# Quarters of the weights in attention1, placed between the transposes and the exponential of a unit

## The chip, the cores and the metric

One program runs on the 8 cores of a Trainium2 chip. The cores exchange nothing; each computes the outputs of its own 64 rows (2 batches, 4 quarters of 256 rows) and, for the attention of the first blocks, everything that these need. The metric is device microseconds of the slowest core for one execution.

## What is computed

Eight blocks in a row, each of the form `x = x + block(layernorm(x))`, on `x` of 2 x 256 x 512 with a context of 2 x 512 x 512, float32. The change touches the third, called attention1 here:

```python
def _L1_xattn_ref(latents, context, Wq, Wk, Wv, Wo):
    # HIDDEN = 512, N_HEADS = 32, HEAD_DIM = 128, N_KV_HEADS = 4, N_GROUPS = 8
    hidden_states = jnp.concatenate([context, latents], axis=1)
    q = (latents @ Wq).reshape(b, q_len, N_KV_HEADS, N_GROUPS, HEAD_DIM)
    k = (hidden_states @ Wk).reshape(b, kv_len, N_KV_HEADS, HEAD_DIM)
    v = (hidden_states @ Wv).reshape(b, kv_len, N_KV_HEADS, HEAD_DIM)
    scale = 1.0 / math.sqrt(HEAD_DIM)
    scores = jnp.einsum('bqhgd,bkhd->bhgqk', q, k) * scale
    attn = jax.nn.softmax(scores.astype(jnp.float32), axis=-1).astype(q.dtype)
    out = jnp.einsum('bhgqk,bkhd->bqhgd', attn, v)
    out = out.reshape(b, q_len, N_HEADS * HEAD_DIM)
    return out @ Wo
```

Ahead of it are a quantised product with the context and a gated feed-forward block; behind it a block of 8 experts, a second attention with 8 key heads, a second feed-forward block, a cross attention and a router.

## The kernel before, in words

Every function `*_steps` writes out a list of steps by hand, and the list is the order of the program. Each engine (TensorE = PE, ScalarE = ACT, VectorE = DVE, GpSimd = POOL, SyncE = SP, which issues the loads) walks the same list in its own loop, emits its share of each step and keeps count of the semaphores. No scheduler moves anything; an engine runs its instructions in the order of the list and runs ahead of the others as far as its waits let it.

Products are exact to float32 by splitting an operand into a high part (fp32r) and a low part, the remainder; `mm3` (L718, L719, L720) does high x high, high x low and low x high.

attention1 has 64 units, one for each of 32 heads and each of 2 tiles of 128 rows, in 8 groups of 8 units; unit `u` has group `j = u // 8` and place `r = u % 8`. The steps of a unit:

- `S` (scores): PE makes 128 x 768 scores in one of two pairs of banks, and waits first for the exponential that reads the pair's old contents. DVE takes the negated maximum, `nbias` (L1396).
- `X` (exponential): ACT, L1196, 128 x 768 into `prob`, with the row sums in `rsum`; it waits for `nbias`.
- `R`: DVE takes the reciprocal of the sums (L1408), POOL scales `prob` by it (L1617).
- `T` (transposes): PE transposes `prob` in two halves of three 128 x 128 blocks (L911), each into one of two banks `T`; ACT copies the high part `PT_hi` (L1203), DVE takes the low part `PT_lo` (L1250), which frees the bank.

Turn `u` of the loop has `S` of unit `u + 2`, `T` of unit `u`, `X` of unit `u + 2`, then the product of this turn, then a part of the weights, then `R` of unit `u + 2`. The text calls the turn itself unit `u`; so in unit 19 stand S 21, T 19, X 21 and R 21. The products by place `r`: 0 `PV` of four heads' rows (probabilities by values, 18 products of 512 columns), 1 and 2 output products `Wo` (6 of 512 columns), 3 `q` (queries of the next group, 24 of 256 columns), 4 none, 5 `PV`, 6 `q` and `Wo`, 7 `Wo`. Groups 3 and 5 also have a key product `K` at places 2 and 4. The last group has no `q`, so none at places 3 and 4. The first group has `V` and `K` products at places 0, 1 and 4, none at 2. Each product has a high copy on ACT (`QX_hi` L1182, `OX_hi` L1208) and a low part on DVE (`QX_lo` L1379, `OX_lo` L1250), or an addition to X on DVE (L1426), and these stand in the list at the product's place.

The weights come in loads of 128 x 2048 (`W`, L676 on SP, which waits until the low parts of the buffer's last contents are done), alternately query weights into buffer A (at place 6) and output weights into buffer B (at place 2). A load is split in `n` parts: `HI` is ACT's copy of `raw` to `w_hi` (L1121), `LO` the remainder, of which POOL takes 0.625 (L1563) and DVE 0.375 (L1374). In a quarter, 512 columns, that is 320 and 192. `HI` waits for the load, and for all products that stand ahead of it in the list, since they may read the buffer's old contents:

```python
if c.any("g_full"):
    act.wait_ge(sem("g_full"), c.at("g_full"))
```

A product that reads the buffer waits for all low parts of the load. One part is taken from `pieces` in each unit, at its end, just ahead of `R`. The first load of A is split in halves (units 0 and 1), all others in quarters.

Of the kernel before, what the change touches and what calls it, by code (L numbers as in the profile page):

```python
# [30 lines left out]
B, SQ, D = 2, 256, 512  # L31
# [28 lines left out]
def tiles_of(block):  # L60

    return TT if block <= 4 else 1
# [69 lines left out]
def split(load, n=1):  # L132
    return [(k, load, i, n) for i in range(n) for k in ("HI", "LO")]
# [89 lines left out]
def followed(block, jobs):  # L223

    out = []
    for tt in range(tiles_of(block)):
        out += [*jobs[tt], ("bn", block, tt)]
    return out + [("xn", block, tt) for tt in range(tiles_of(block))]


def turned(block):
    return [("xnT", tt) for tt in range(tiles_of(block))]
# [30 lines left out]
def attention1_steps():  # L263


    units = 8 * GROUPS
    per_kv = units // KV_HEADS[2]

    def brought(load, n):

        parts = split(load, n)
        return [[("W", load), *parts[0:2]], *[parts[i:i + 2] for i in range(2, 2 * n, 2)]]

    out = [("begin",), ("V", 0, 0), ("V", 1, 0), *turned(2), ("V", 2, 0), ("K", 0, 1), ("q", 0, 0), ("V", 3, 0), ("W", ("B", "w_o2", 0)),
           ("S", 0), ("S", 1), ("X", 0), ("R", 0), ("X", 1), ("R", 1), ("V", CT, 0), ("q", 0, 1)]
    out_parts = split(("B", "w_o2", 0), 4)
    pieces = [*brought(("A", "w_q2", 1), 2), *[out_parts[i:i + 2] for i in range(0, 8, 2)]]
    beside = {0: [("V", CT + 1, 0)], 1: [("K", 1, 0)], 4: [("K", 1, 1)]}
    for u in range(units - 2):
        j, r = divmod(u, 8)  # L280
        more = j + 1 < GROUPS
        out += [("S", u + 2), ("T", u), ("X", u + 2)]
        if r == 0 and j:
            out += [("PV", 2 * j - 1)]
        if r == 1 and j:
            out += [("Wo", 2)]
        if r == 2 and j:
            out += [("Wo", 3)]
        if r == 3 and more:
            out += [("q", j + 1, 0)]  # L290
        if u % per_kv in (per_kv - 6, per_kv - 4) and per_kv < u < units - per_kv:
            out += [("K", u // per_kv + 1, (u % per_kv - per_kv + 6) // 2)]
        out += beside.get(u, [])
        if r == 5:
            out += [("PV", 2 * j)]
        if r == 6:
            out += [*([("q", j + 1, 1)] if more else []), ("Wo", 0)]
        if r == 7:
            out += [("Wo", 1)]

        if r == 2 and j:
            pieces = brought(("B", "w_o2", j), 4)
        if r == 6 and j + 2 < GROUPS:
            pieces = brought(("A", "w_q2", j + 2), 4)
        if r == 6 and j + 2 == GROUPS:
            pieces = brought(("A", "w_ex", 0), 4)
        out += [*(pieces.pop(0) if pieces else []), ("R", u + 2)]

    return out + [("W", ("B", "w_ex", 1)), ("W", ("A", "w_ex", 2)), ("T", units - 2), ("Wo", 0), ("T", units - 1), ("Wo", 1), ("PV", 2 * GROUPS - 1),
                  *followed(3, [[("Wo", 2)], [("Wo", 3)]])]  # L310
# [102 lines left out]
def blocks_of_steps(blocks):  # L413
    return [start_steps(), ffn_steps(), attention1_steps(), experts_steps(), attention2_steps(), ffn2_steps(),
            cross_steps(), router_steps()][:blocks]
# [1297 lines left out]
```

## Time and profile before

| | us |
|---|---|
| median of 2 runs (725.04 to 726.0) | 725.52 |
| profiled execution | 727.66 |
| span of its slowest core (core 7) | 725.9 |
| spans of the eight cores | 714.9 to 725.9 |
| attention1 on core 7, about | 109 to 400 |

The page shows one execution on its slowest core. It lists for each engine the busy time, then the groups of instructions by source line, with the time that the engine stood idle just before them and what released it; the other views list waits, the busy time in chosen stretches, and the instructions in order of time. A line such as L1250 can be that of a helper, so tiles tell the use: `PT_lo` is the low part of the transposed probabilities, `w_B_lo` that of buffer B.

### The profile page before, as it was taken

The page shows a single profiled execution, that of the slowest core. Times are in us where ns is not written, and L with a number is a line of the kernel's source. Part 1 is how long each engine was busy: PE and PEld are TensorE (multiplying, and loading weights), DVE is VectorE, ACT ScalarE, POOL GpSimd, SP SyncE. Part 2 cuts the span into 40 slices and gives each one's busy share as a digit, 9 for nine tenths or more (in the row PEclk, how much of TensorE's full clock was granted, in tenths as well). Part 3 has the DMA queues.
Part 4 walks back from the last instruction along what each step waited for, and adds up shares of the span by engine and source line. Part 5 has one row for each costly group of instructions (what it writes and reads, how often), then busy time and mean ns, then how long its engine had stood idle before and what let it go on. Part 6 is the DMA issues. An engine that isn't in the chain of part 4 may idle for free.

```text
span 725.9 us, 10136 instructions; the slowest of 8 cores (714.9 to 725.9 us)
## 1 busy us (share of the span) xinstructions
PE 660.3 (91%) x3771; PEld 555.2 (76%) x3771; DVE 442.5 (61%) x803; ACT 340.7 (47%) x742; POOL 268.4 (37%) x240
## 2 busy tenths in 40 slices
PE   3799899999999999999998799998999999899874
PEld 1687687988888988898876577887988889669452
DVE  5567645676776777677774488524444448668403
ACT  3454526665665666566663144535666437210000
POOL 3397704443443344434452267203333327300000
PEclk9799999999999999999999899999999999899975
DMA  7444410212111111111103155106333564787500
GB/s 218 146 174 138 181 59 0 79 55 100 60 59 59 59 59 59 59 58 60 59 1 116 58 174 174 59 9 215 125 117 117 175 191 157 217 283 250 194 0 8
DMA packets 15120, 79.49 MB, mean 110 GB/s; under 512 B 2272, under 2 KB 2400, under 8 KB 7904
## 3 DMA queue, kind: packets, MB, share of 16 engines
q1 hardware_dynamic: 15072, 78.84, 32.0%
q8 instruction: 31, 0.51, 0.3%
q14 instruction: 17, 0.14, 0.1%
HBM read 78.70 MB, written 0.13 MB: 109 GB/s over the span
## 4 chain that ended last, share of the span: by engine, by line
PE 73%; DVE 11%; issue 8%; ACT 5%; POOL 1%; DMA 1%; ACTq 0%; POOLq 0%; SPq 0%; DVEq 0%
PE banks L718 18%; PE banks L720 18%; PE banks L719 17%; PE banks L911 6%; PE banks L869 4%; PE banks L1001 3%; PE banks L944 2%; PE banks L1010 1%; DVE w_dn_lo L1374 1%; DVE w_A_lo L1374 1%; ACT w_B_hi L1121 1%; ACT w_A_hi L1121 1%; PE banks L954 1%; PE banks L761 1%; DVE w_B_lo L1374 1%
## 5 line engine op out<-in xcount | busy, mean ns | idle before, releaser
L1563 POOL TENSOR_TENSOR w_B_lo<-raw_B,w_B_hi 128x320 fp32r<-128x320 f32 (+4 forms) x58 | 88.0, 1525 | 78.2 <-ACT w_B_hi L1121 78.1
L1617 POOL TENSOR_SCALAR prob<-prob,rinv 128x768 f32<-128x768 f32 x80 | 72.4, 907 | 89.5 <-DVE rinv L1408 89.5
L1563 POOL TENSOR_TENSOR w_A_lo<-raw_A,w_A_hi 128x320 fp32r<-128x320 f32 (+4 forms) x45 | 62.2, 1386 | 100.5 <-ACT w_A_hi L1121 100.5
L1203 ACT ACTIVATE PT_hi<-banks 128x384 fp32r<-128x384 f32 x160 | 69.6, 488 | 34.0 <-PE banks L911 33.9
L1250 DVE TENSOR_TENSOR PT_lo<-banks,PT_hi 128x384 fp32r<-128x384 f32 x160 | 80.8, 545 | 0.3 <-ACT PT_hi L1203 0.3
L1196 ACT ACTIVATE prob<-banks,nbias 128x768 f32<-128x768 f32 x64 | 57.8, 903 | 39.5 <-DVE nbias L1396 39.4
L911 PE MATMUL banks<-ident,prob 128*128 128x128 f32 x480 | 66.4, 274 | 10.6 <-DVE PT_lo L1250 7.1
L911 PEld LDWEIGHTS banks<-ident,prob 128*128 128x128 f32 x480 | 54.0, 140 | 14.9 <-POOL prob L1617 9.2
L1396 DVE TENSOR_REDUCE nbias<-banks 128x1 f32<-128x768 f32 x64 | 60.1, 941 | 0.0
L718 PE MATMUL banks<-KX_hi,QX_hi 128*128 128x512 f32 (+1 forms) x160 | 55.5, 347 | 0.0
L718 PE MATMUL banks<-H_hi,w_A_hi 128*128 128x256 f32 x176 | 52.4, 298 | 3.0 <-issue 1.5
L720 PE MATMUL banks<-KX_hi,QX_lo 128*128 128x512 f32 (+1 forms) x160 | 54.0, 337 | 0.0
L719 PE MATMUL banks<-KX_lo,QX_hi 128*128 128x512 f32 (+1 forms) x160 | 54.0, 337 | 0.0
L718 PE MATMUL banks<-PT_hi,VX_hi 128*128 128x512 f32 (+1 forms) x144 | 53.2, 370 | 0.0
L720 PE MATMUL banks<-PT_hi,VX_lo 128*128 128x512 f32 (+1 forms) x144 | 51.2, 356 | 0.0
L719 PE MATMUL banks<-PT_lo,VX_hi 128*128 128x512 f32 (+1 forms) x144 | 51.1, 355 | 0.0
L720 PE MATMUL banks<-H_hi,w_A_lo 128*128 128x256 f32 x176 | 50.6, 287 | 0.0
L719 PE MATMUL banks<-H_lo,w_A_hi 128*128 128x256 f32 x176 | 50.5, 287 | 0.0
L1121 ACT ACTIVATE w_B_hi<-raw_B 128x512 fp32r<-128x512 f32 (+2 forms) x58 | 47.1, 830 | 4.6 <-PE banks L720 2.6
L1591 POOL TENSOR_TENSOR rstd<-var,neg_half 128x1 f32<-128x1 f32 x13 | 8.5, 656 | 108.7 <-DVE var L1285 108.7
L1374 DVE TENSOR_TENSOR w_B_lo<-raw_B,w_B_hi 128x192 fp32r<-128x192 f32 (+3 forms) x46 | 38.1, 834 | 13.8 <-ACT w_B_hi L1121 13.1
L1250 DVE TENSOR_TENSOR OX_lo<-banks,OX_hi 128x512 fp32r<-128x512 f32 x16 | 11.1, 692 | 48.7 <-ACT OX_hi L1208 48.7
(265 smaller groups left out, 1674.7 us busy)
## 6 DMA issues: line engine op xcount, KB each, us to landing
raw_B<-in_w_o SPq DMA_DIRECT2D x15, 1024.0 KB, 6.0
raw_A<-in_w_q SPq DMA_DIRECT2D x12, 1024.0 KB, 5.8
scale<-in_scale_w SPq DMA_DIRECT2D x6, 1024.0 KB, 13.7
raw_A<-in_w_ex SPq DMA_DIRECT2D x4, 1024.0 KB, 5.6
raw_B<-in_w_ex SPq DMA_DIRECT2D x4, 1024.0 KB, 5.4
raw_A<-in_w_gu SPq DMA_DIRECT2D x6, 512.0 KB, 3.6
raw_C<-in_w_k SPq DMA_DIRECT2D x3, 1024.0 KB, 8.2
raw_Q<-in_w_q SPq DMA_DIRECT2D x3, 1024.0 KB, 9.8
```

Source lines behind the costliest of these rows:

```text
L718: nc.tensor.matmul(o, a[0], b[0], start=start, stop=False)
L719: nc.tensor.matmul(o, a[0], b[1], start=False, stop=False)
L720: return nc.tensor.matmul(o, a[1], b[0], start=False, stop=stop)
L911: m = nc.tensor.transpose(t[:, m_ * P:m_ * P + P], probs(block, u)[:, kk:kk + P], ident[:, :])
L1121: copy(w[slot][0][:, at:end], raw[slot][:, at:end], ACT.Copy).then_inc(sem("hi_" + slot), 1)
L1196: copy(probs(block, u)[:, :], S[u % 2], ACT.Exp, bias=nbias[:, u % 4:u % 4 + 1], scale=scale, accum_out=rsum[:, u % 4:u % 4 + 1]).then_inc ...
L1203: copy(turned_probs(block, u, 0, half), src, ACT.Copy).then_inc(sem("hi"), 1)
L1250: tt_(dst, src, f32(hi_), ALU.subtract).then_inc(sem(done), 1)
L1374: tt_(w[slot][1][:, at:end], raw[slot][:, at:end], f32(w[slot][0][:, at:end]), ALU.subtract)\
L1396: nc.vector.reduce_max(nbias[:, u % 4:u % 4 + 1], S[u % 2], AX.X, negate=True).then_inc(sem("bias"), 1)
L1563: return nc.gpsimd.tensor_tensor(dst, src, f32(hi_), ALU.subtract)
L1617: nc.gpsimd.tensor_scalar(p[:, :], p[:, :], rinv[:, u % 4:u % 4 + 1], 1.0, ALU.mult, ALU.mult)\
```

## The change

In units 0 to 61 a part of the weights goes ahead of the exponential, behind the transposes, except at places 2 and 6, where the load is issued: there the first quarter stays at the end. The first load of A is split in quarters, and the parts of the first group stand in a table, `first`: for each unit the part at its end, then the one ahead of the exponential. The calls of the other steps are as before, and no product, load or wait is added or taken away other than by the split.

```diff
--- before.py
+++ after.py
@@ -271,15 +271,24 @@
         parts = split(load, n)
         return [[("W", load), *parts[0:2]], *[parts[i:i + 2] for i in range(2, 2 * n, 2)]]
 
+    def early(r):
+        return first[u][1] if u in first else pieces.pop(0) if pieces and r not in (2, 6) else []
+
+    def late(r):
+        return first[u][0] if u in first else pieces.pop(0) if pieces and r in (2, 6) else []
+
     out = [("begin",), ("V", 0, 0), ("V", 1, 0), *turned(2), ("V", 2, 0), ("K", 0, 1), ("q", 0, 0), ("V", 3, 0), ("W", ("B", "w_o2", 0)),
            ("S", 0), ("S", 1), ("X", 0), ("R", 0), ("X", 1), ("R", 1), ("V", CT, 0), ("q", 0, 1)]
-    out_parts = split(("B", "w_o2", 0), 4)
-    pieces = [*brought(("A", "w_q2", 1), 2), *[out_parts[i:i + 2] for i in range(0, 8, 2)]]
+    out_parts = [split(("B", "w_o2", 0), 4)[i:i + 2] for i in range(0, 8, 2)]
+    query_parts = brought(("A", "w_q2", 1), 4)
+    first = {0: (query_parts[0], []), 1: (query_parts[2], query_parts[1]), 2: (out_parts[0], query_parts[3]),
+             3: ([], out_parts[1]), 4: ([], out_parts[2]), 5: ([], out_parts[3])}
+    pieces = []
     beside = {0: [("V", CT + 1, 0)], 1: [("K", 1, 0)], 4: [("K", 1, 1)]}
     for u in range(units - 2):
         j, r = divmod(u, 8)
         more = j + 1 < GROUPS
-        out += [("S", u + 2), ("T", u), ("X", u + 2)]
+        out += [("S", u + 2), ("T", u), *early(r), ("X", u + 2)]
         if r == 0 and j:
             out += [("PV", 2 * j - 1)]
         if r == 1 and j:
@@ -304,7 +313,7 @@
             pieces = brought(("A", "w_q2", j + 2), 4)
         if r == 6 and j + 2 == GROUPS:
             pieces = brought(("A", "w_ex", 0), 4)
-        out += [*(pieces.pop(0) if pieces else []), ("R", u + 2)]
+        out += [*late(r), ("R", u + 2)]
 
     return out + [("W", ("B", "w_ex", 1)), ("W", ("A", "w_ex", 2)), ("T", units - 2), ("Wo", 0), ("T", units - 1), ("Wo", 1), ("PV", 2 * GROUPS - 1),
                   *followed(3, [[("Wo", 2)], [("Wo", 3)]])]
```

DVE in units 18 to 21, before. `w_B_lo` is its share of a quarter, `QX_lo` the low part of the first query product of group 3 in unit 19, the reduction the maximum of a unit's scores:

```order
L1426 TENSOR_TENSOR X<-banks,X 128x512
L1374 TENSOR_TENSOR w_B_lo<-raw_B,w_B_hi 128x192
L1408 RECIPROCAL rinv<-rsum 128x1
L1396 TENSOR_REDUCE nbias<-banks 128x1
L1250 TENSOR_TENSOR PT_lo<-banks,PT_hi 128x3x128 x2
L1379 SCALAR_TENSOR_TENSOR QX_lo<-banks,QX_hi 128x512
L1374 TENSOR_TENSOR w_B_lo<-raw_B,w_B_hi 128x192
L1408 RECIPROCAL rinv<-rsum 128x1
L1396 TENSOR_REDUCE nbias<-banks 128x1
L1250 TENSOR_TENSOR PT_lo<-banks,PT_hi 128x3x128 x2
L1374 TENSOR_TENSOR w_B_lo<-raw_B,w_B_hi 128x192
```

and after:

```order
L1383 TENSOR_TENSOR w_B_lo<-raw_B,w_B_hi 128x192
L1417 RECIPROCAL rinv<-rsum 128x1
L1405 TENSOR_REDUCE nbias<-banks 128x1
L1259 TENSOR_TENSOR PT_lo<-banks,PT_hi 128x3x128 x2
L1383 TENSOR_TENSOR w_B_lo<-raw_B,w_B_hi 128x192
L1388 SCALAR_TENSOR_TENSOR QX_lo<-banks,QX_hi 128x512
L1417 RECIPROCAL rinv<-rsum 128x1
L1405 TENSOR_REDUCE nbias<-banks 128x1
L1259 TENSOR_TENSOR PT_lo<-banks,PT_hi 128x3x128 x2
L1383 TENSOR_TENSOR w_B_lo<-raw_B,w_B_hi 128x192
L1417 RECIPROCAL rinv<-rsum 128x1
```

The low part of the quarter stood behind `QX_lo` and ahead of the reciprocal; now it stands ahead of `QX_lo`, and the next one between the PT low parts and the reciprocal.

POOL in units 0 to 3, before; the rows on `prob` are the scaling:

```order
L1617 TENSOR_SCALAR prob<-prob,rinv 128x768 x2
L1563 TENSOR_TENSOR w_A_lo<-raw_A,w_A_hi 128x640
L1617 TENSOR_SCALAR prob<-prob,rinv 128x768
L1563 TENSOR_TENSOR w_A_lo<-raw_A,w_A_hi 128x640
L1617 TENSOR_SCALAR prob<-prob,rinv 128x768
L1563 TENSOR_TENSOR w_B_lo<-raw_B,w_B_hi 128x320
L1617 TENSOR_SCALAR prob<-prob,rinv 128x768
L1563 TENSOR_TENSOR w_B_lo<-raw_B,w_B_hi 128x320
```

and after:

```order
L1626 TENSOR_SCALAR prob<-prob,rinv 128x768 x2
L1572 TENSOR_TENSOR w_A_lo<-raw_A,w_A_hi 128x320
L1626 TENSOR_SCALAR prob<-prob,rinv 128x768
L1572 TENSOR_TENSOR w_A_lo<-raw_A,w_A_hi 128x320 x2
L1626 TENSOR_SCALAR prob<-prob,rinv 128x768
L1572 TENSOR_TENSOR w_A_lo<-raw_A,w_A_hi 128x320
L1572 TENSOR_TENSOR w_B_lo<-raw_B,w_B_hi 128x320
L1626 TENSOR_SCALAR prob<-prob,rinv 128x768
L1572 TENSOR_TENSOR w_B_lo<-raw_B,w_B_hi 128x320
```

Two low parts of 640 columns have become four of 320, of which the second and the third have no scaling between them, and the first quarters of B follow closer.

ACT in units 60 to 62, before; `OX_hi` is the copy of the last PV but one, in unit 61:

```order
L1196 ACTIVATE prob,rsum<-banks,nbias 128x768
L1121 ACTIVATE w_B_hi<-raw_B 128x512
L1203 ACTIVATE PT_hi<-banks 128x3x128 x2
L1196 ACTIVATE prob,rsum<-banks,nbias 128x768
L1208 ACTIVATE OX_hi<-banks 128x512
L1121 ACTIVATE w_B_hi<-raw_B 128x512
L1203 ACTIVATE PT_hi<-banks 128x3x128 x4
```

and after:

```order
L1205 ACTIVATE prob,rsum<-banks,nbias 128x768
L1212 ACTIVATE PT_hi<-banks 128x3x128 x2
L1130 ACTIVATE w_B_hi<-raw_B 128x512
L1205 ACTIVATE prob,rsum<-banks,nbias 128x768
L1217 ACTIVATE OX_hi<-banks 128x512
L1212 ACTIVATE PT_hi<-banks 128x3x128 x4
L1217 ACTIVATE OX_hi<-banks 128x512
```

The last quarter of B stood behind `OX_hi`; now it stands ahead of the exponential and of `OX_hi`.

## Rows read from the trace of the kernel before

**Rows 1.** Busy time of each engine, with counts, and granted clock (PEclk)

```profile
109.00:398.00 289.00, 277.97 (x1680) 244.74 (x1679) 200.31 (x386) 173.29 (x358) 119.54 (x126) 1.00 0.17 59
```

**Rows 2.** PE waits, 109 to 396 us: total, times, longest

```profile
PE banks L911 <- DVE PT_lo L1250: 4.4, 4, 1.1
```

**Rows 3.** Timeline of PE: start, duration, instruction, idle before it and its releaser

```profile
127.08 0.88 PE L911 MATMUL banks<-ident,prob 128*128 128x128 f32 x6 [1.77 <-POOL prob L1617]
...
203.85 0.92 PE L911 MATMUL banks<-ident,prob 128*128 128x128 f32 x6 [1.10 <-DVE PT_lo L1250]
...
377.39 0.88 PE L911 MATMUL banks<-ident,prob 128*128 128x128 f32 x6 [0.75 <-POOL prob L1617]
...
380.26 0.87 PE L911 MATMUL banks<-ident,prob 128*128 128x128 f32 x6 [0.95 <-POOL prob L1617]
...
387.63 0.50 PE L718 MATMUL banks<-w_B_hi,OX_hi 128*128 128x512 f32 x1 [1.71 <-DVE w_B_lo L1374]
```

**Rows 4.** Timeline of ACT, units 19 to 20

```profile
198.25 0.91 ACT L1196 ACTIVATE prob<-banks,nbias 128x768 f32<-128x768 f32 x1 [0.53 <-DVE nbias L1396]
...
200.03 0.60 ACT L1182 ACTIVATE QX_hi<-banks 128x512 fp32r<-128x512 f32 x1 [0.79 <-PE banks L720]
200.52 0.63 ACT L1121 ACTIVATE w_B_hi<-raw_B 128x512 fp32r<-128x512 f32 x1
```

**Rows 5.** Timeline of DVE in the same units

```profile
200.66 0.69 DVE L1379 SCALAR_TENSOR_TENSOR QX_lo<-banks,QX_hi 128x512 fp32r<-128x512 f32 x1 [1.51 <-ACT QX_hi L1182]
201.27 1.05 DVE L1374 TENSOR_TENSOR w_B_lo<-raw_B,w_B_hi 128x192 fp32r<-128x192 f32 x1
202.24 0.15 DVE L1408 RECIPROCAL rinv<-rsum 128x1 f32<-128x1 f32 x1
202.31 0.93 DVE L1396 TENSOR_REDUCE nbias<-banks 128x1 f32<-128x768 f32 x1
203.17 1.01 DVE L1250 TENSOR_TENSOR PT_lo<-banks,PT_hi 128x384 fp32r<-128x384 f32 x2
```

**Rows 6.** Timeline of POOL in the same units

```profile
201.23 0.87 POOL L1563 TENSOR_TENSOR w_B_lo<-raw_B,w_B_hi 128x320 fp32r<-128x320 f32 x1 [2.33 <-ACT w_B_hi L1121]
202.49 0.91 POOL L1617 TENSOR_SCALAR prob<-prob,rinv 128x768 f32<-128x768 f32 x1 [0.39 <-DVE rinv L1408]
```

**Rows 7.** ACT, POOL (two rows) and DVE ahead of the wait at 127.08

```profile
123.09 1.05 ACT L1121 ACTIVATE w_A_hi<-raw_A 128x1024 fp32r<-128x1024 f32 x1
...
124.22 1.92 POOL L1563 TENSOR_TENSOR w_A_lo<-raw_A,w_A_hi 128x640 fp32r<-128x640 f32 x1 [1.69 <-ACT w_A_hi L1121]
126.12 0.90 POOL L1617 TENSOR_SCALAR prob<-prob,rinv 128x768 f32<-128x768 f32 x1
...
125.57 1.01 DVE L1250 TENSOR_TENSOR PT_lo<-banks,PT_hi 128x384 fp32r<-128x384 f32 x2
```

**Rows 8.** Timeline of ACT: PT copies in a unit without a product

```profile
378.10 0.86 ACT L1203 ACTIVATE PT_hi<-banks 128x384 fp32r<-128x384 f32 x2
```

**Rows 9.** Timeline of DVE: OX low part ahead of the wait at 387.63

```profile
385.93 0.69 DVE L1250 TENSOR_TENSOR OX_lo<-banks,OX_hi 128x512 fp32r<-128x512 f32 x1 [2.63 <-ACT OX_hi L1208]
```

**Rows 10.** Timeline of DVE: maxima of two units, an output product between them

```profile
191.56 0.93 DVE L1396 TENSOR_REDUCE nbias<-banks 128x1 f32<-128x768 f32 x1
...
194.41 0.94 DVE L1396 TENSOR_REDUCE nbias<-banks 128x1 f32<-128x768 f32 x1
```

**Rows 11.** Timeline of PE (transposes of units 18 and 19) and of POOL

```profile
193.22 0.82 PE L911 MATMUL banks<-ident,prob 128*128 128x128 f32 x6
...
196.32 0.81 PE L911 MATMUL banks<-ident,prob 128*128 128x128 f32 x6
...
195.14 0.91 POOL L1617 TENSOR_SCALAR prob<-prob,rinv 128x768 f32<-128x768 f32 x1
```

**Rows 12.** Low parts by tile, A and B, DVE alone: duration in ns, min/median/max

```profile
L1374 DVE TENSOR_TENSOR w_A_lo<-raw_A,w_A_hi x30: 357/359/1052, 119.7 to 372.5; 128x192 fp32r<-128x192 f32 x28, 128x384 fp32r<-128x384 f32 x2
...
L1374 DVE TENSOR_TENSOR w_B_lo<-raw_B,w_B_hi x32: 358/1040/1055, 127.2 to 386.5; 128x192 fp32r<-128x192 f32 x32
```


## The prediction

> **What bounds the kernel now.** The page's busy times come first: TensorE (PE) is the only engine near full over the whole span. The change touches attention1 alone, so the next view is that stretch. Of the 289 us from 109 to 398, PE is busy for 278.0 at a granted clock of 1.00, VectorE (DVE) for 200.3, ScalarE (ACT) for 173.3 and GpSimd (POOL) for 119.5 [rows 1]. All that an order of other engines can give there is what PE idles, 289 - 278.0 = 11.0 us, 1.5% of the span. The waits say where it is: four waits of 1.1 us with the same releaser, the low part of the transposed probabilities [rows 2], and the timeline shows one of them at 203.85, besides 1.77 at 127.08, 0.75 and 0.95 at 377.39 and 380.26, and 1.71 at 387.63 [rows 3]. That is 9.6; the rest, 11.0 - 9.6 = 1.4, stands ahead of the last output product, which follows the last PV through ScalarE and VectorE, and no weights are in that path.
>
> Then each wait is followed back through the three other engines; that gives the terms.
>
> **Term 1, the four waits in the middle.** They stand at the second transposes (T 21 in the case shown) after the first query product of a group, where a unit has no product of its own: groups 1, 2, 4 and 6, as groups 3 and 5 have a key product there. The chain before: ScalarE copies the queries at 200.03, and only then the quarter of the weights, at 200.52, since that step waits for all products issued so far [rows 4]. VectorE, after the low part of the queries, takes the low part of the quarter, 1.05 us from 201.27. The reciprocal, the maximum of the next unit (202.31) and the PT low parts (203.17) queue behind it [rows 5]. The first PT low part frees the bank that PE's transposes at 203.85 want. POOL runs the quarter's other low part, then the scaled probabilities, 202.49 to 203.40 [rows 6]; that too would allow the transposes no earlier than about 203.46.
>
> After the change the quarter stands ahead of unit 21's exponential, over 2 us before the query product ends. Its copy costs 0.62 us and falls into the gap in which ScalarE waits 0.53 us for the maximum, so the exponential moves by about 0.1 us. Its low part on VectorE falls where VectorE waits for the queries (1.51 us idle there); even at 1.05 us it fits. So the reciprocal starts where the low part did, 201.27 for 202.24, and everything behind it is 0.97 us earlier: PT low part 202.20, transposes 202.88. PE is free at 203.85 - 1.10 = 202.75, so the wait falls to 0.13. What is late next is still the PT low part, with POOL's scaling ending at 202.43. Sum: 4 x 0.96 = 3.8 us. Bounds: nothing, and the whole 4 x 1.10 = 4.4.
>
> **Term 2, the first load in quarters.** Before 127.08 the halves cost POOL 1.92 us each (640 columns) and ScalarE 1.05; the scaled probabilities end at 127.02 and PE goes on at 127.08 [rows 3, 7]. A quarter costs 0.62 on ScalarE and 0.87 on POOL [rows 4, 6], up to 0.4 + 1.0 = 1.4 us less in this chain; VectorE's own part, if it keeps POOL's back, takes a little of that: 1.3. The two instructions more on ScalarE (2 x 0.62 - 1.05 = 0.2 us for each half split) lie in its idle time. But the same transposes also want the PT low part, which began at 125.57 and gets no earlier: if VectorE's share finds POOL's already running, it takes 1.05, and the maximum and the PT low part behind it go to 125.7. Its first half then ends at 126.25 and the transposes start at about 126.35, the second half 0.5 later. I take 0.6 us; bounds 0 and 1.3.
>
> **Term 3, the end.** Units 59 and 60 have no product, so the loop of ScalarE and VectorE shows: from T 60 to T 61 it is 2.87 us [rows 3], which is about exponential 0.9, copy of the quarter 0.62, low part and reciprocal 0.4, maximum 0.94. With the copy ahead of the exponential it lies beside the maximum, and the loop is ScalarE's own work, PT copies 0.86 [rows 8] + 0.62 + 0.9 + 0.1 = 2.5, or a little more where the low part is blocked. Two such loops give 2 x 0.37 = 0.7; I take 0.65 of the 0.75 + 0.95; bounds 0 and 1.7. Behind the last PV but one, VectorE's OX low part ends at 385.93 + 0.69 = 386.62 [rows 9], and the output product at 387.63 still waits for the quarter's low part. After the change that quarter is done before PV ends, and about 0.95 us goes; then OX is last. Bounds 0 and 1.7. Term 3: 1.6 us.
>
> **What costs nothing, and what covers it.** 47 of 64 quarters move ahead of an exponential, and with each come its copy (0.62), its low part on VectorE and on POOL. In a unit with an output product, PE takes 193.22 to 196.32 = 3.10 us [rows 11]; the exponential 0.1 us later is covered, as PE's next score product in that bank comes a unit later. No transfer is added. SP's next load into a buffer goes out when its low parts are done, so earlier than now, and its first quarter is wanted where it was. The waits on products by the moved copies are for ones already past, so nothing queues behind them.
>
> **The cover that could fail is VectorE's.** Its own round in a unit with an output product is 191.56 to 194.41, 2.85 us [rows 10] with a low part of 0.36. A low part that starts behind POOL's lasts 1.05 [rows 12]: the round is then 2.85 + 0.69 = 3.54, longer than PE's 3.10. VectorE was mostly ahead with buffer A's quarters, median 0.36 us, and mostly behind with B's, median 1.04 [rows 12]; after the change it comes from the PT low parts at about the moment the copy ends, with A's too, and may lose. Two things take the lag of 0.44: the PV units between, with 18 products of 512 columns to the output product's 6, and unit 2 of each group, whose quarter stays at the end. And POOL's scaled probabilities come earlier, since POOL's low part no longer waits for the output product: they ended at 195.14 + 0.91 = 196.05, 0.27 ahead of the transposes at 196.32 [rows 11], and now need not wait for it, 0.87 us at least. I take nothing for it.
>
> The Trainium skill, page "SBUF — State Buffer", section "Who interferes with whom", says that a VectorE instruction with two SBUF inputs contends with a GpSimd instruction that reads SBUF, and that issue order decides who is blocked for the other's whole length. By that rule the trace's two durations, about 1.05 and 0.36 [rows 12], are one effect, and the trace agrees: VectorE's, started at 201.27 behind POOL's at 201.23, ended at 202.32, just after POOL's 202.10 [rows 5, 6]. The rule speaks against this change, as it makes the longer duration the usual one. With all of it on the path the sum would be the first rival's, 729.2; with the cover of the rows it stays 719.5.
>
> **Sum.** 3.8 + 0.6 + 1.6 = 6.0 us. The sum is made against the profiled execution, 727.66 us with a span of 725.9, and gives 721.6. The median of the runs is 725.52, 2.1 us lower; I take the stalls to be the same in every run, so the prediction is 725.5 - 6.0 = 719.5.
>
> **Rivals.**
> 1. VectorE becomes the bound in the units with an output product. Place: the units at the ends of groups and after PV, two of every group, 14 in all, where a quarter is moved. Price: 0.69 us each if no lag is made up, 9.7 us; 725.5 - 6.0 + 9.7 = 729.2, slower. It decides once VectorE's round is above PE's 3.10. For it: 3.54 above. Against: the PV unit between any two such pairs, and the 0.36 of unit 2. Chance 0.10.
> 2. The wait is replaced. The blocked low part and the exponential behind the copy delay maximum and PT low parts as much as the old order did, and the four waits stay; only the last 0.95 us and the start's 0.6 are gained, 724.0. For it: PE's releaser at 203.85 is the PT low part, not the scaled probabilities. Against: 1.51 us idle on VectorE ahead of QX low. Chance 0.17.
> 3. VectorE mostly gets its share first. Then the waits go nearly whole: 4.4 + 1.3 + 1.7 + 1.7 = 9.1, at 716.4. For it: it was first with most of A's quarters [rows 12]. Against: it arrives later than before. Chance 0.10.
>
> The forecast has 0.63, with 717.5 to 721.5 as its own range. To hold 8 in 10, the range goes from 715.5, which holds rival 3 with a little to spare, to 724.5, which does so for rival 2; rival 1 and the tails stay out. 2% is 14.5 us, about what a measurement of this kernel can tell from no change. PE's idle time there is 11.0 in all, so faster by over 2% would need something not in the profile: 0.01. Slower by over 2% would need rival 1 at twice its price: 0.01. Within 2%: 0.98.
>
> **What would show it.** In the new profile PE's waits from 109 to 396 should be near 3.5 us instead of 9.6: the four at about 0.1 to 0.3, the one of T 3 about 1.2, 387.63's below 0.9. The quarter's copies should stand between PT copies and exponential, and VectorE's low parts should have a mean nearer 1.0 than the mix of before. Wrong would be: a new wait of PE on PT low parts or scaled probabilities in units with an output product; the four waits at 0.8 or more; any change outside attention1.

## The result, and the profile after

| | before | changed |
|---|---|---|
| median, us | 725.80 | 719.31 |
| profiled execution, us | 727.66 | 718.26 |
| its span on core 7, us | 725.9 | 716.5 |

The ratio of the two is 0.9909, with a 95% interval of 0.9895 to 0.9924. That is 6.6 us less (5.5 to 7.6), clear of the noise and within 2%. Two executions of each kernel were several per cent slower, with a lower clock on some cores: the medians take them in, and every ratio here leaves such executions out.

The stretch of attention1, from the busy times of each engine in it (columns as in [rows 1]):

```profile
109.00:392.00 283.00, 278.53 (x1682) 244.95 (x1681) 197.41 (x389) 170.58 (x358) 118.71 (x128) 1.00 0.17 60
```

PE idles 283 - 278.53 = 4.5 us where it idled 11.0 [rows 1]. The waits of PE up to the last but one output product, which answer to [rows 2]:

```profile
PE banks L920 <- DVE PT_lo L1259: 1.5, 2, 1.1
PE banks L727 <- issue: 0.8, 1, 0.8
```

The four waits of 1.1 us are gone from the list, and so is the one on the low part of buffer B. In order of time, answering to [rows 3]:

```profile
125.17 0.92 PE L920 MATMUL banks<-ident,prob 128*128 128x128 f32 x6 [1.11 <-DVE PT_lo L1259]
...
198.02 0.82 PE L920 MATMUL banks<-ident,prob 128*128 128x128 f32 x6
...
200.02 0.92 PE L920 MATMUL banks<-ident,prob 128*128 128x128 f32 x6
...
373.58 0.92 PE L920 MATMUL banks<-ident,prob 128*128 128x128 f32 x6 [0.41 <-DVE PT_lo L1259]
...
380.06 0.47 PE L727 MATMUL banks<-w_B_hi,OX_hi 128*128 128x512 f32 x1 [0.80 <-issue]
```

The transposes of unit 3 still wait, 1.11 for 1.77. Those of unit 21, at 200.02, follow those of unit 20 by 2.00 us; before it was 203.85 - 200.88 = 2.97. The row shows no idle time, as what is left, about 0.13, is hidden by the modelled ends. Unit 61 waits 0.41, unit 60 no longer shows a wait, and the output product at 380.06 waits 0.80. The view names no releaser for it, but the quarter's last low part had ended at 376.73, and OX's low part ended at 379.27 + 0.69 = 379.96 (VectorE's row):

```profile
379.27 0.69 DVE L1259 TENSOR_TENSOR OX_lo<-banks,OX_hi 128x512 fp32r<-128x512 f32 x1 [2.54 <-ACT OX_hi L1217]
```

So it waits for OX. VectorE, ScalarE and POOL around unit 21, which answer to [rows 4 to 6] (start, duration, instruction, idle before it), VectorE first:

```profile
194.64 1.01 DVE L1259 TENSOR_TENSOR PT_lo<-banks,PT_hi 128x384 fp32r<-128x384 f32 x2
195.56 0.99 DVE L1383 TENSOR_TENSOR w_B_lo<-raw_B,w_B_hi 128x192 fp32r<-128x192 f32 x1
197.80 0.69 DVE L1388 SCALAR_TENSOR_TENSOR QX_lo<-banks,QX_hi 128x512 fp32r<-128x512 f32 x1 [1.24 <-ACT QX_hi L1191]
198.41 0.15 DVE L1417 RECIPROCAL rinv<-rsum 128x1 f32<-128x1 f32 x1
198.47 0.94 DVE L1405 TENSOR_REDUCE nbias<-banks 128x1 f32<-128x768 f32 x1
199.33 1.01 DVE L1259 TENSOR_TENSOR PT_lo<-banks,PT_hi 128x384 fp32r<-128x384 f32 x2
```

ScalarE:

```profile
194.74 0.64 ACT L1130 ACTIVATE w_B_hi<-raw_B 128x512 fp32r<-128x512 f32 x1
195.26 0.90 ACT L1205 ACTIVATE prob<-banks,nbias 128x768 f32<-128x768 f32 x1
...
197.17 0.60 ACT L1191 ACTIVATE QX_hi<-banks 128x512 fp32r<-128x512 f32 x1 [0.91 <-PE banks L729]
```

POOL:

```profile
195.46 0.88 POOL L1572 TENSOR_TENSOR w_B_lo<-raw_B,w_B_hi 128x320 fp32r<-128x320 f32 x1
198.66 0.91 POOL L1626 TENSOR_SCALAR prob<-prob,rinv 128x768 f32<-128x768 f32 x1 [2.32 <-DVE rinv L1417]
```

The low part of the quarter, 0.99 us from 195.56, now lies in the time in which VectorE waited for the queries, and 1.24 us of waiting is left behind it. The reciprocal starts right after QX's low part. The copy of the quarter runs 194.74 to 195.38, beside the maximum and the PT low parts; the exponential follows at once.

**A finer measure than the time.** The instructions of PE are the same in the same order, and its granted clock is at its full level (1.00) in the stretch on all eight cores of both kernels, so the distance between the transposes of one unit and those of the unit before, read from the timeline, tells where a kernel gained. These distances mostly agree within 0.02 us from run to run and core to core, with 0.05 to 0.09 at a unit here and there, where the times of two runs differ by 1 us and more. "Unit 13: -0.97" means that its transposes stand 0.97 us closer behind those of unit 12 than before. The changed kernel:

| unit | 3 | 13 | 21 | 37 | 53 | 60 | 61 | 63 | from 0 to 63 |
|---|---|---|---|---|---|---|---|---|---|
| us | -0.67 | -0.98 | -0.97 | -0.98 | -0.96 | -0.62 | -0.27 | -0.92 | -6.34 |

No other unit moves by over 0.04. The other cores agree: from unit 0 to unit 63 the eight took 274.56 to 274.66 us before and 268.15 to 268.31 in the changed kernel. The span of core 7 fell by 9.4. Of the 3.1 us beyond the 6.34, 1.25 lies ahead of unit 0's transposes, which came at 113.24 for 114.49, and the rest behind attention1. The change moves nothing in either part, and the cores of one execution differ there by more than that: ahead of unit 0's transposes they took 111.1 to 114.5 us before and 112.6 to 113.9 after, behind those of unit 63 329.2 to 336.7 before and 329.0 to 334.9 after. The medians, 6.5 apart, agree with 6.3 from attention1 and nothing elsewhere.

### The profile page after: what moved, and what is told of

Read it like the earlier page. It is cut to its first block, busy times and chain, and to the rows that moved or that the text cites. A ratio compares the mean times of both kernels' runs of the same rounds, so it can differ in the third digit from the quotient of the medians.

```text
span 716.5 us, 10144 instructions; the slowest of 8 cores (709.8 to 716.5 us)
## 1 busy us (share of the span) xinstructions
PE 657.6 (92%) x3771; PEld 553.5 (77%) x3771; DVE 440.4 (61%) x805; ACT 339.5 (47%) x744; POOL 268.8 (38%) x242
## 4 chain that ended last, share of the span: by engine, by line
PE 68%; DVE 12%; issue 8%; DMA 5%; ACT 4%; POOL 2%; SPq 0%; ACTq 0%; POOLq 0%; DVEq 0%
PE banks L727 18%; PE banks L729 18%; PE banks L728 18%; PE banks L920 6%; PE banks L878 3%; DMA scale<-in_scale_w 2%; DMA raw_C<-in_w_k 1%; DVE w_dn_lo L1383 1%; DVE w_A_lo L1383 1%; DMA pk<-in_packed_w 1%; PE banks L953 1%; ACT w_B_hi L1130 1%; PE banks L770 1%; POOL w_B_lo L1572 1%; ACT w_C_hi L1130 1%
## 5 line engine op out<-in xcount | busy, mean ns | idle before, releaser
L1383 DVE TENSOR_TENSOR w_B_lo<-raw_B,w_B_hi 128x192 fp32r<-128x192 f32 (+3 forms) x46 | 35.8, 782 | 10.2 <-ACT w_B_hi L1130 9.8
L1130 ACT ACTIVATE w_A_hi<-raw_A 128x512 fp32r<-128x512 f32 (+2 forms) x47 | 36.4, 783 | 9.3 <-PE banks L729 9.3
```

Of the source, the lines that this page charges most:

```text
L1130: copy(w[slot][0][:, at:end], raw[slot][:, at:end], ACT.Copy).then_inc(sem("hi_" + slot), 1)
L1383: tt_(w[slot][1][:, at:end], raw[slot][:, at:end], f32(w[slot][0][:, at:end]), ALU.subtract)\
```

## The experiments

The theory was that of the prediction: each PE wait is the end of a chain through VectorE or POOL in which one quarter stood, in or just behind the last unit with a product. Its main rivals were that VectorE becomes the bound in units with an output product, and that the gain belongs to the spreading as a whole.

### One part of the change alone

e1_first_only: of the changed kernel, only the table of the first group.

```diff
     def early(r):
-        return first[u][1] if u in first else pieces.pop(0) if pieces and r not in (2, 6) else []
+        return first[u][1] if u in first else []

     def late(r):
-        return first[u][0] if u in first else pieces.pop(0) if pieces and r in (2, 6) else []
+        return first[u][0] if u in first else pieces.pop(0) if pieces else []
```

> Only the first group's table and the first load in quarters, every other quarter at the end of its unit as before. My theory: the transposes of unit 3 stand 0.67 us earlier behind those of unit 2 than before, all later distances between transposes are those of before, the four waits of 1.10 and the 1.71 ahead of the output product stay; the time is 0.7 below before. Rival (the gain of a stage belongs to the spreading as a whole): some of the later waits change too, by over 0.2.

Unit 3: -0.67, no other distance changed by over 0.04; -0.69 in all. Its one time, 725.56, was 0.8 under its neighbour's median of 726.36.

e2_place3, e3_places45 and e4_buffer_a are the kernel before with a test in the loop, the places being (3,), (4, 5) and (7, 0, 1), from unit 6 on:

```diff
+    def is_early(u):
+        return u > 5 and u % 8 in (3,)
...
-        out += [("S", u + 2), ("T", u), ("X", u + 2)]
+        out += [("S", u + 2), ("T", u), *(pieces.pop(0) if pieces and is_early(u) else []), ("X", u + 2)]
...
-        out += [*(pieces.pop(0) if pieces else []), ("R", u + 2)]
+        out += [*(pieces.pop(0) if pieces and not is_early(u) else []), ("R", u + 2)]
```

> Only the quarter at place 3 of each group goes ahead of the exponential. My theory: this one quarter holds the four middle waits, so each falls from 1.10 to about 0.13 and the transposes of units 13, 21, 37 and 53 come 0.97 us earlier each, 3.9 in all; unit 61 or 60 of the last group, where this is the quarter of unit 59, gains up to 0.4 more; the wait ahead of the output product stays at about 1.7; time about 721.5 against 725.6. Rival (the quarters of place 4 and 5 are needed too, since they stand between PT low parts and reciprocal): the four waits fall by less than 0.5 each, time above 723.

> Only the quarters at places 4 and 5 go ahead of the exponential. My theory: the four middle waits stay at 1.10; the wait of unit 61's transposes falls by about 0.4, and the last output product comes about 0.95 earlier behind them; in all 1.3 us. Rival: the four waits move too.

> Only the quarters of buffer A at places 7, 0 and 1 go ahead of the exponential. My theory: these 21 quarters free nothing on PE, since PE has an output product or a PV there, so every distance between transposes stays within 0.05 of before and the time within 0.5 us. Rival (VectorE's low part behind the PT low parts lengthens its round to over PE's 3.10): new waits on PT low parts in units 8, 9, 10 of a group, 0.4 us each, and 2 to 6 us more.

| kernel | 3 | 13 | 21 | 37 | 53 | 60 | 61 | 63 | 0 to 63 |
|---|---|---|---|---|---|---|---|---|---|
| e1, first group | -0.67 | | | | | | | | -0.69 |
| e2, place 3 | | -0.97 | -0.96 | -0.98 | -0.97 | | -0.33 | | -4.36 |
| e3, places 4, 5 | | | | | | | | -0.93 | -1.11 |
| e4, places 7, 0, 1 | | | | | | -0.63 | | | -0.74 |
| changed kernel | -0.67 | -0.98 | -0.97 | -0.98 | -0.96 | -0.62 | -0.27 | -0.92 | -6.34 |

An empty cell is within 0.05. Most of these kernels, here and below, have only one time to compare, which says nothing at this size: e3 724.46 and e4 728.46 beside 726.36 before, e5 723.99, e6 726.80 and e7 720.06 beside 727.57, e9 728.28 beside 730.10, e12 727.39 beside 727.08. The distances are read in their stead. e2 came to 723.63 against 726.36, ratio 0.9953 (0.9938 to 0.9968), 3.4 us less (2.3 to 4.5), against 4.1 expected and 4.36 from the distances. The parts add up: 0.69 + 4.36 + 1.11 + 0.74 = 6.90, against 6.34; single units of 0.04 to 0.05 make up most of the difference. The seven quarters of place 3 are the four middle waits, whole. The rival "spreading as a whole" falls.

e4 brought no wait in the units with an output product, and neither does the changed kernel; VectorE's rival is out for these quarters. The waits of PE in e4, in the view that answers to [rows 2]:

```profile
PE banks L914 <- DVE PT_lo L1253: 4.4, 4, 1.1
PE banks L914 <- POOL prob L1620: 2.7, 2, 1.8
PE banks L721 <- DVE w_B_lo L1377: 1.7, 1, 1.7
```

But e4's expectation missed elsewhere. I had said that buffer A's quarters free nothing, and unit 60 came 0.63 earlier; in e3 unit 61 did not move, where I had 0.4. My reading of the last group (term 3) had nearly the right sum, by luck, in partly wrong places.

### What makes unit 60 wait

First guess: the quarter of unit 57, the last of buffer A, as the last moved one ahead of unit 60.

```diff
+    def is_early(u):
+        return u == 57
```

> The kernel before, with one quarter alone, the last of buffer A in unit 57, ahead of the exponential. My theory (the wait of unit 60's transposes is the tail of the loop copy, low part, reciprocal, maximum, exponential that runs from unit 57 on, and one round of it shortened there shortens the wait there): the transposes of unit 60 come 0.63 us earlier behind those of 59, all else within 0.05; 0.6 us less in all. Rival (unit 60's wait belongs to the quarters of units 58 and 59, as I had taken it): no distance changes by over 0.1.

Unit 60: -0.13 only, -0.19 in all. The theory as written fell, and the rival's "no distance by over 0.1" nearly held. The maxima of before from unit 56 on give the better reading. They stand in VectorE's rows:

```profile
368.34 0.69 DVE L1250 TENSOR_TENSOR OX_lo<-banks,OX_hi 128x512 fp32r<-128x512 f32 x1 [3.54 <-ACT OX_hi L1208]
368.94 1.05 DVE L1374 TENSOR_TENSOR w_A_lo<-raw_A,w_A_hi 128x192 fp32r<-128x192 f32 x1
...
369.99 0.93 DVE L1396 TENSOR_REDUCE nbias<-banks 128x1 f32<-128x768 f32 x1
...
372.85 0.94 DVE L1396 TENSOR_REDUCE nbias<-banks 128x1 f32<-128x768 f32 x1
...
375.71 0.94 DVE L1396 TENSOR_REDUCE nbias<-banks 128x1 f32<-128x768 f32 x1
...
378.57 0.94 DVE L1396 TENSOR_REDUCE nbias<-banks 128x1 f32<-128x768 f32 x1
```

They follow each other by 2.86 us from the PV's low part (OX) on. PE's units there are 3.10 long, so it is not PE that paces them but the loop; the low part of 1.05 us behind OX put it late, and it makes up only 0.24 a unit. That lag, and not the units 59 and 60 themselves, is what unit 60 meets.

```diff
+    def is_early(u):
+        return u == 56
```

> The kernel before, with one quarter alone, that of unit 56 behind the PV, ahead of the exponential. My new theory (the low part behind the PV puts VectorE's maxima about 1 us behind PE, and the loop of 2.86 us makes up only 0.24 a unit against PE's 3.10, so the lag is still there where the products end): the transposes of unit 60 come 0.5 to 0.63 us earlier behind those of 59, all else within 0.05. Rival (each of the quarters of units 55 to 57 holds a part of it): 0.1 to 0.3.

Unit 60: -0.79, more than the 0.5 to 0.63 expected, and unit 61 +0.14, as the shorter wait leaves more for the next; 0.65 for the two, and no other unit moved by over 0.04. The first maximum behind OX then starts 0.67 us behind OX's start, where it was 1.65, and the third stands 3.08 behind the second, at PE's pace: the lag is gone. VectorE's rows of e12:

```profile
368.48 0.69 DVE L1253 TENSOR_TENSOR OX_lo<-banks,OX_hi 128x512 fp32r<-128x512 f32 x1 [3.28 <-ACT OX_hi L1211]
...
369.15 0.94 DVE L1399 TENSOR_REDUCE nbias<-banks 128x1 f32<-128x768 f32 x1
...
372.02 0.94 DVE L1399 TENSOR_REDUCE nbias<-banks 128x1 f32<-128x768 f32 x1
...
375.10 0.96 DVE L1399 TENSOR_REDUCE nbias<-banks 128x1 f32<-128x768 f32 x1
...
378.09 0.94 DVE L1399 TENSOR_REDUCE nbias<-banks 128x1 f32<-128x768 f32 x1
```

So unit 60's wait is the case of the four middle ones: a quarter's low part behind a long product, and a unit without a product before the lag is made up. What unit 61 gained, 0.33 in e2, belongs to place 3, the quarter of unit 59.

### How much cover VectorE has

> The changed kernel, with VectorE's low part of every quarter in attention1 done twice, the second behind the first: at least 0.36 + 0.1 us more for each of 64. My theory (VectorE's time is covered wherever PE has a product, and lies in a chain only where a unit has none): the distances between transposes grow by about 0.45 at unit 3 and at units 60 and 61, stay within 0.05 in the four middle places and in all units with an output product; in all 1 to 1.5 us more than the changed kernel. Rival (VectorE's round is the bound, or nearly, in units with an output product): new waits of 0.2 us or more in units 8 to 11 of each group, and 4 us or more in all.

```diff
+                        if block == 2:
+                            chain(tt_(w[slot][1][:, at:end], raw[slot][:, at:end], f32(w[slot][0][:, at:end]), ALU.subtract))
                         tt_(w[slot][1][:, at:end], raw[slot][:, at:end], f32(w[slot][0][:, at:end]), ALU.subtract)\
                             .then_inc(sem("lo_" + slot), 1)
```

Against the changed kernel: unit 3 +0.40, unit 4 +0.42, unit 60 +1.37, unit 61 -0.08, in all +2.08; units 13, 21, 37 and 53 within 0.01 and no unit with an output product at places 7 to 2 changed. Twice the low part in 64 units costs 2.1 us, where 64 times 0.36 alone would be 23. The rival is out: no wait came in its units, and the sum is half of its 4 us. So even in the changed kernel VectorE could take about 0.4 us more in each of those units with PE none the later. My size was low, 1 to 1.5. I had not counted unit 4, whose product ahead (the queries) waits for all low parts of buffer A: the last ended at 127.79, and the first query product began at 127.84. And I had priced unit 60 as one low part, where the lag of several units meets: from unit 56 on VectorE's maxima start at 365.22, 368.98 and 372.81, so 3.76 and 3.83 apart, against PE's 3.10. All this is core 7. On cores 2 and 3 unit 4 is 1.5 us longer still, with the same wait of 1.5 at unit 3, since their clock fell there (see the last section); all other distances agree within 0.1.

The cover shows in VectorE's rows of e5 at places 6 and 7: both low parts are there, VectorE does not wait at all, and the next maximum still starts at PE's pace, 3.12 us after the one before:

```profile
180.12 0.36 DVE L1384 TENSOR_TENSOR w_A_lo<-raw_A,w_A_hi 128x192 fp32r<-128x192 f32 x1
180.51 0.91 DVE L1385 TENSOR_TENSOR w_A_lo<-raw_A,w_A_hi 128x192 fp32r<-128x192 f32 x1
...
181.42 0.93 DVE L1407 TENSOR_REDUCE nbias<-banks 128x1 f32<-128x768 f32 x1
182.27 1.00 DVE L1259 TENSOR_TENSOR PT_lo<-banks,PT_hi 128x384 fp32r<-128x384 f32 x2
183.20 0.36 DVE L1384 TENSOR_TENSOR w_A_lo<-raw_A,w_A_hi 128x192 fp32r<-128x192 f32 x1
183.59 0.36 DVE L1385 TENSOR_TENSOR w_A_lo<-raw_A,w_A_hi 128x192 fp32r<-128x192 f32 x1
...
184.54 0.94 DVE L1407 TENSOR_REDUCE nbias<-banks 128x1 f32<-128x768 f32 x1
```

e7_after_pool_all is the changed kernel with nothing of these low parts on VectorE (in `piece`):

```diff
+    if n > 1 and array_of(load) in ("w_q2", "w_o2"):
+        share = 1
```

> The changed kernel, with all low parts of quarters in attention1 on GpSimd, so that nothing of VectorE's can be blocked by them. My theory (the blocking costs nothing where there is cover): the four middle places stay as in the changed kernel, unit 3's wait falls by about 0.3, and with the last group the change in all is between -0.7 and +0.3 us. Rival (the blocked low parts of 0.7 to 1.05 us still cost time in the changed kernel): 1 us or more less.

In all -6.29 against before, 0.05 from the changed kernel: unit 3 -0.39 and unit 4 +0.62 against it, the four middle ones within 0.01, 60 and 61 +0.22 and -0.38. Without VectorE's share units 3 and 61 come 0.4 sooner each, and with POOL's longer one units 4 and 60 come later; where PE has a product nothing changed. So VectorE's low parts, blocked or not, do cost 0.4 at units 3 and 61, but to give them to POOL gains nothing in all.

e6_before_pool_all is the same edit to the kernel before:

> The kernel before, with all 512 columns of a quarter's low part on GpSimd (about 1.39 us) and none on VectorE. My theory (two chains end nearly together at the middle waits, VectorE's through the low part to the PT low part, and GpSimd's through the low part to the scaled probabilities at 203.40): with VectorE's share gone the wait hangs on GpSimd, low part 201.23 to 202.62, scaling to 203.53, transposes at 203.6; each of the four falls by about 0.25 only, 1.0 in all. Rival (VectorE's low part alone makes the wait): the four fall to about 0.1 each, 3.9 us in all.

Units 13, 21, 37 and 53: -0.41, -0.39, -0.41 and -0.39, and the units behind them -0.06 to -0.08, so 0.47 a place. Unit 3 +0.45, where POOL now had 1024 columns of each half, unit 60 +0.26, 61 -0.43, 63 +0.19, and unit 4 +1.55; in all +0.15. The 1.55 at unit 4 is no chain of waits. PE waited 2.23 us ahead of unit 3's transposes, and then its granted clock was 0.50 for some 3 us, on all eight cores (rows in the last section); at the full clock the sum would be about -1.4. The rival's 0.97 a place is out: without VectorE's low part the wait hangs on POOL's scaling, as the expectation had it. PE's waits from 150 to 230 us:

```profile
PE banks L913 <- POOL prob L1619: 1.4, 2, 0.7
```

The size expected was 0.25, and 512 columns took POOL 1.28 us, not the 1.39 that I had scaled from 320. Two chains ended close together there, and the change shortened both.

### A version with the hole filled

e8_short_key_in_unit2 goes on from the changed kernel:

```diff
-    beside = {0: [("V", CT + 1, 0)], 1: [("K", 1, 0)], 4: [("K", 1, 1)]}
+    beside = {0: [("V", CT + 1, 0)], 1: [("K", 1, 0)], 2: [("K", 1, 1)]}
```

> The changed kernel, with the short key product (12 products of 256 columns, 1.4 us) in unit 2, which has none, and no longer in unit 4. My theory (a unit without a product behind a long one is where PE waits, and the wait is small where the quarter stands ahead of the exponential): unit 3's wait of 1.11 goes whole, unit 5's transposes get one of 0.1 to 0.3; 0.9 us less than the changed kernel, about 718.4. Rival (the wait moves with the hole): unit 5 waits 1.0 or more, no change.

From 0 to 63 it is -7.47, 1.13 less than the changed kernel. Unit 3's wait is gone, and unit 5, which lost 1.43 us of product, stands 1.13 closer, so up to 0.3 of wait is left there, too short for the list; the 0.4 in it is unit 61's. The rival, 1.0 or more at unit 5, is out. Waits of PE in the view of [rows 2]:

```profile
PE banks L727 <- issue: 0.8, 1, 0.8
PE banks L920 <- DVE PT_lo L1259: 0.4, 1, 0.4
```

The median was 718.72, ratio to before 0.9890 (0.9870 to 0.9910). Since the times could not tell the two versions apart, both ran again on one chip:

> The changed kernel once more, beside the next one on the same chip: 6 us under the kernel before.

> The version with the short key product in unit 2. From its distances between transposes: 1.1 us under the changed kernel, a ratio to before of about 0.0015 less than that one's, which the times may not tell apart.

Before 730.10 on that chip, the changed kernel 723.04, ratio 0.9905 (0.9889 to 0.9921), the new version 722.15, ratio 0.9893 (0.9878 to 0.9909). The order is as expected; the intervals overlap, and the distances (-6.35 and -7.36) are what shows the 1.0 us.

## Why the prediction was right, and where not

The time was forecast as 719.5 and measured as 719.31, and the whole gain as 6.0 against 6.34 from the distances and 6.6 (5.5 to 7.6) from the ratio.

- **Term 1**, 4 x 0.96 = 3.8: measured 0.98, 0.97, 0.98, 0.96 = 3.89. The chain as told is shown: the low part moved into VectorE's wait (the rows above), PT's low part came 0.97 earlier, e2 gives the term with one quarter in eight, and e6 shows POOL's scaling as the next wait.
- **Term 2**, 0.6: measured 0.67, by e1 alone. The blocked low part in the chain is in the trace, behind KX's low part, and PT's low part is the releaser. VectorE's rows of the changed kernel:

```profile
121.98 0.69 DVE L1259 TENSOR_TENSOR KX_lo<-banks,KX_hi 128x512 fp32r<-128x512 f32 x1 [0.72 <-ACT KX_hi L1163]
122.58 1.05 DVE L1383 TENSOR_TENSOR w_A_lo<-raw_A,w_A_hi 128x192 fp32r<-128x192 f32 x1
...
123.62 0.93 DVE L1405 TENSOR_REDUCE nbias<-banks 128x1 f32<-128x768 f32 x1
124.48 1.01 DVE L1259 TENSOR_TENSOR PT_lo<-banks,PT_hi 128x384 fp32r<-128x384 f32 x2
```

- **Term 3**, 1.6: measured 0.62 + 0.27 + 0.92 = 1.81. The last piece (0.95, measured 0.92) is as told; e3 gives it alone, and OX is last. The first piece, 0.65, measured 0.89, was half wrong in its mechanism. The step that failed is "Two such loops give 2 x 0.37": only one is shortened. The loop up to unit 61, with the quarter of unit 59, gave 0.33 in e2 (0.27 in the changed kernel), near its 0.37. The quarter of unit 58, in the loop up to unit 60, stands at place 2 and stays at the end, so the change does not shorten that loop. Unit 60's 0.62 comes from the quarter behind the PV of unit 56, by the lag (e12), which the prediction did not have. That the sum came near, 1.81 for 1.6, is in this part luck.
- **Nothing for the cover.** Held: no new wait in e4 or in the changed kernel, and e5 and e7 bound what it could have been. The fear behind it was half right. The low part does start behind POOL's more often: in 37 of 64 quarters, where it was 24 of 60 (core 7, start against start). But it starts later behind it, and so it is blocked for less: the mean is 0.60 us, where it was 0.63. The low parts after the change, for [rows 12]:

```profile
L1383 DVE TENSOR_TENSOR w_A_lo<-raw_A,w_A_hi x32: 344/356/1052, 118.1 to 365.0; 128x192 fp32r<-128x192 f32 x32
...
L1383 DVE TENSOR_TENSOR w_B_lo<-raw_B,w_B_hi x32: 357/840/1046, 126.1 to 376.0; 128x192 fp32r<-128x192 f32 x32
```

The medians are 0.36 and 0.84, where they were 0.36 and 1.04. With buffer A VectorE starts ahead of POOL or with it in 21 of 32 quarters. So the sentence that the mean would go nearer to 1.0 failed. By the Trainium skill, page "SBUF — State Buffer", section "Who interferes with whom", issue order decides who is blocked. The trace agrees as far as starts show it: behind POOL's, VectorE's took up to 1.05 and POOL's about its 0.87, and in the other 27 quarters VectorE's took about 0.36 and POOL's 1.03 to 1.09. At 183.40 both started within 0.01 us, and it was POOL's that took longer. The delay was less than the other's whole length, which the prediction takes from the same section: POOL's 1.03 to 1.09 is only 0.16 to 0.22 over its 0.87, for an instruction of 0.36 on VectorE. VectorE's row and then POOL's:

```profile
183.40 0.35 DVE L1383 TENSOR_TENSOR w_A_lo<-raw_A,w_A_hi 128x192 fp32r<-128x192 f32 x1
```

```profile
183.40 1.08 POOL L1572 TENSOR_TENSOR w_A_lo<-raw_A,w_A_hi 128x320 fp32r<-128x320 f32 x1 [1.08 <-ACT w_A_hi L1130]
```

- **Rivals.** 1 is out: no distance in its units grew, in the changed kernel, in e4 or in e5. 2 is out by e2, where place 3 alone takes 0.97 off each of the four waits. 3 would have needed 9.1 us; it had 0.67 of the 1.3 at unit 3 and 0.89 of the 1.7 at units 60 and 61.
- **The waits expected in the new profile**, 3.5 us: 2.3 in the list, with 0.13 hidden at each of four places 2.8. Too high by unit 60's.

What stays open: e5 was sized too small at unit 60, where several units' lags meet, and no run here gives a rule for the sum. The prediction named any change outside attention1 as a sign of being wrong: core 7 has 1.25 us less ahead of it and 1.8 behind it, less than the cores of one execution differ by there, and what makes them differ was not followed.

## What to carry to other kernels

Where a hand-written order puts side work at the end of a step, look at which wait the side work inherits: here ScalarE's copy waited for a product that had nothing to do with it, and the other engines' work queued behind. Moved to where each engine already waits for something else, the same instructions cost PE almost nothing at the four middle waits. And when PE stalls, look for the last long product ahead of it and not only at the unit that stalls: an engine whose loop is 0.24 us shorter than PE's carries 1 us of lag for four units. Where two versions of one PE program differ by less than the noise of their times, compare the distances between the same PE instructions, and look first whether the granted clock is the same in both.

## What the runs showed of the hardware

- A low part of VectorE that starts behind POOL's, 0.36 us alone, ends 0.21 to 0.22 us after POOL's instruction. It was so in all 37 cases in the changed kernel, which began 0.04 to 0.74 us behind: 195.56 + 0.99 = 196.55 against POOL's 195.46 + 0.88 = 196.34. So a late start behind POOL costs less than the full 1.05. The one at 122.58, begun 0.04 behind POOL's of 0.87, ended at 123.63 against POOL's 123.41. POOL's row:

```profile
122.54 0.87 POOL L1572 TENSOR_TENSOR w_A_lo<-raw_A,w_A_hi 128x320 fp32r<-128x320 f32 x1 [1.50 <-ACT w_A_hi L1130]
```

- POOL's subtraction took 0.87 us for 320 columns and 1.28 for 512. If it grows evenly between these two sizes, 0.19 of it (0.87 - 320 x 0.41 / 192) does not grow with the columns; that is an estimate. POOL's rows of e6, the low part and a scaling:

```profile
198.01 1.28 POOL L1565 TENSOR_TENSOR w_B_lo<-raw_B,w_B_hi 128x512 fp32r<-128x512 f32 x1 [0.89 <-ACT w_B_hi L1123]
199.26 0.92 POOL L1619 TENSOR_SCALAR prob<-prob,rinv 128x768 f32<-128x768 f32 x1
```

- A wait of PE can cost more than its own length. In e6 PE stood idle for 2.23 us ahead of unit 3's transposes, then ran at a granted clock of 0.50, its 1.2 GHz level, from about 128 to 131.4 us on core 6, and a product of 256 columns started every 0.21 us instead of every 0.12; that added 1.5 us, and it was so on all eight cores. Before, after 1.77 us of idle time at the same place, the clock stayed at 1.00 on all eight. In e5 PE stood idle for 1.5 us ahead of the same transposes, and the query product behind them came 0.4 us later than in the changed kernel: the clock fell to 0.50 on cores 2 and 3, at a cost of 1.5 us again, and stayed at 1.00 on the other six. No run shows what decides between these cores. PE's rows of e6:

```profile
127.81 1.27 PE L913 MATMUL banks<-ident,prob 128*128 128x128 f32 x6 [2.23 <-POOL prob L1619]
...
129.30 0.41 PE L722 MATMUL banks<-H_hi,w_A_lo 128*128 128x256 f32 x1
...
131.62 0.28 PE L721 MATMUL banks<-H_lo,w_A_hi 128*128 128x256 f32 x1
```
